# Graph attention over 100,000 edges: the targets' scores picked on VectorE instead of by TensorE matmuls

## The chip, the cores and the metric

One core of one Trainium2 chip runs the whole kernel in one launch. The metric is device microseconds of an execution. A core has TensorE (PE; its weight loads are listed as PEld), VectorE (DVE), ScalarE (ACT), GpSimd (POOL) and SyncE (SP), with queues of their own, that meet only at semaphores. SBUF is the on-chip memory, PSUM the accumulators that TensorE writes, and DRAM tensors are reached by DMA.

## The reference, cut to what matters

Four layers follow each other: a two-layer graph attention network (GAT), a feed-forward layer of experts, a graph layer with edge weights, and a batch feed-forward layer. The change touches the GAT alone, with 6250 nodes of 256 features and 100,000 edges that are sorted by their target `dst`:

```python
def gat_layer(x, W, a_l, a_r, b, src, dst, num_nodes):
    heads, d = a_l.shape
    z = (x @ W).reshape(num_nodes, heads, d)
    el = jnp.einsum('nhd,hd->nh', z, a_l)
    er = jnp.einsum('nhd,hd->nh', z, a_r)
    e = el[src] + er[dst]
    e = jnp.where(e > 0, e, NEG_SLOPE * e)
    m = jax.ops.segment_max(e, dst, num_segments=num_nodes)
    ex = jnp.exp(e - m[dst])
    s = jax.ops.segment_sum(ex, dst, num_segments=num_nodes)
    alpha = ex / s[dst]
    msg = z[src] * alpha[:, :, None]
    out = jax.ops.segment_sum(msg, dst, num_segments=num_nodes)
    return out + b[None, :, :]
```

The first layer has two heads of 128, the second one head of 256. `er[dst]`, the target's score for each edge, is what the change computes in another way.

## The kernel before

`plan_steps` prepares tables from the sorted targets. `attention_rows` ("rows1") makes the first layer's node table: each row has z, a column of ones, and the two scores `el` and `er` of each head; `er` is also stored alone, split into three bf16 parts whose sum is the f32 value (`split`). Then `edge_walk` runs twice: walk 1 with H = 2 heads, walk 2 with H = 1. Walk 1 also makes the second layer's node table as it goes along (`SecondRows`, whose `scale`, `turn`, `products`, `head`, `copy_out` and `split` are units of 128 nodes). The other layers follow; the third walk (`mean_walk`) gathers rows in the same manner.

A walk takes the edges in 98 steps of 1024 edges, 8 tiles of 128, and its engines go through the steps in 49 pairs. Edges lie on the 128 partitions. As targets are sorted, the 1024 edges of a step fall into a window of 80 nodes (`WIN`).

- GpSimd (`gather`, L605) fetches the source rows of one tile by one indirect DMA, whose 128 indices lie in SBUF (`idx`): 8 a step, 784 a walk. Buffers for four pairs are there, so gathers of a step wait for the TensorE products of the step eight before (`done8`) and for indices that ScalarE has copied (`copy_idx`, L619).
- SP (`load`) fetches, three pairs ahead, four things a step: `dstB`, the targets as int16 copied to 80 partitions; `erw`, the window's `er` parts; `R` and `rr`, which mark where segments begin and end. A load waits for the columns of the pair that had the buffers before (`cols4`).
- VectorE (`scores`): `spread` (L825) compares `dstB` with the window's node numbers and makes `S0T`, an 80 x 2048 bf16 one-hot, nodes on the partitions. `hot` (L832) makes `S0`, the one-hot with edges on the partitions, 128 x 8 x 80 f32, one a step. Then `maxima`: scans along the rows (L837, L838), a wait for TensorE to turn their ends (`turn_ends`, L719, L720), scans over tiles (L846, L848), a wait for `turn_ins` (L725, L726; L853 is behind it), two more scans (L855, L857). This finds per edge the largest `el` of its target's segment.
- TensorE (`columns`) then brings it all to edges on partitions in the PSUM tile `psC`: 16 bf16 matmuls of `S0T` and `erw` (L732), one for the window's first node (L734), two for ends (L735, L736) and a transpose (L737).
- VectorE (`weights`): `logits` (L863 to L875) sums the three parts and forms the scores; ScalarE's exponentials (L633) follow; `hots` (L887 in walk 1) and ScalarE's 16 scalings a pair (L642) weigh the one-hots, and TensorE (`products`, L753, L755) multiplies them with the gathered rows into the window's sums, which ScalarE copies out and stores to `agg` (`window`).

The order on each engine is written out by hand. In pair p TensorE does the products of pair p and, between their quarters, the turns for pair p + 2 and at the end its columns. VectorE does in one turn `weights` of pair p + 1, `split` of a node unit, `scores` of pair p + 2, `scale` of a node unit. `winx` and `Wp`, the second operands of L832 and L887, are kept in PSUM (`work`).

Of the kernel before, what the change touches and what calls it, by code (L numbers as in the profile page):

```python
# [28 lines left out]
NT, CT = 112, 4  # L29
# [74 lines left out]
def plan_steps(nc, io, keep, dram):  # L104


    with Phase(nc, "plan") as ph:
# [4 lines left out]
        dst16 = ph.sb("dst16", [GROUPS, per, TILE], I16)  # L112
# [42 lines left out]
        def _(sp):  # L155
# [19 lines left out]
            sp.dma_start(dram["dst16"], dst16[:, :, :].rearrange("p r e -> p (r e)")).then_inc(stored, 16)  # L175
            sp.dma_start(dram["rr"], rr[:, :, :, :].rearrange("p c h r -> p (c h r)")).then_inc(stored, 16)
            sp.wait_ge(stored, 128)
# [27 lines left out]
        def _(dve):  # L205
# [71 lines left out]
            dve.tensor_copy(dst16[:, :, :], dst[:, :, 1:TILE + 1])  # L277
# [49 lines left out]
class SecondRows:  # L327
# [3 lines left out]
    def __init__(self, ph, io, keep, dram):  # L331
# [11 lines left out]
        self.parts = [ph.sb(f"n_parts{k}", [TILE, 3], BF16) for k in range(2)]  # L343
        self.r1, self.r2 = ph.sb("n_r1", [TILE, 1]), ph.sb("n_r2", [TILE, 1])
# [103 lines left out]
    def split(self, dve, v, k):  # L448
        dve.wait_ge(self.z_copied1, v + 2)
        er = self.z[k][:, D + 2:D + 3]  # L450
        p = [self.parts[k][:, q:q + 1] for q in range(3)]
        dve.tensor_copy(p[0], er)
        dve.drain()
        dve.tensor_tensor(self.r1[:, :], er, p[0], ALU.subtract)
        dve.drain()
        dve.tensor_copy(p[1], self.r1[:, :])
        dve.drain()
        dve.tensor_tensor(self.r2[:, :], self.r1[:, :], p[1], ALU.subtract)
        dve.drain()
        dve.tensor_copy(p[2], self.r2[:, :])  # L460
        dve.drain().then_inc(self.er_done, 1)
# [3 lines left out]
def edge_walk(nc, keep, dram, name, table, heads, nodes=None):  # L465
# [9 lines left out]
    er_rows = dram["er2"] if H == 2 else dram["er1"]  # L475
    agg = dram["agg"]
    with Phase(nc, name) as ph:
# [17 lines left out]
        S0T = ph.sb("hotT", [WIN, PT * TILE], BF16)  # L495
# [2096 lines left out]
```

## Time and profile before

| what | value |
|---|---|
| median of 3 runs | 4553.75 us (4549.86 to 4556.52) |
| the profiled execution, its own time | 4552.49 us |
| its span, first to last instruction | 4550.5 us |
| mean granted TensorE clock | 0.792 of full speed |
| busy: PE / PEld / DVE / ACT / POOL | 2937.8 / 2038.0 / 1619.3 / 1500.8 / 2628.1 us |
| packets, volume of DMA | 391524, 620.03 MB |

Busy times are shares of the whole span and average over stages that have different limits; each stage has to be read by itself. Idle time is listed with what ended it; "issue" is a wait for nothing that the profile shows. Working of GpSimd on an indirect DMA is the making of its descriptors; the rows land later.

### The profile page before, as it was taken

How to read it: one execution, taken by the hardware profiler on the slowest of the kernel's cores; microseconds unless marked ns; L12 is line 12 of the kernel's file. 1: busy time of each engine (PE TensorE's matmuls, PEld its weight loads, DVE VectorE, ACT ScalarE, POOL GpSimd, SP SyncE). 2: the span in 40 equal slices, each digit the busy share in tenths (PEclk: the TensorE clock that was granted, in tenths of full speed). 3: DMA queues.
4: the chain of work that ended last, by engine and by line, in shares of the span. 5: the costliest groups of instructions: out<-in, count | busy, mean ns of one | idle time of the engine just before them, and what ended most of it. 6: DMA issues, size and time to landing. Idle time of an engine off the chain costs nothing. (4 is left out here: it accounts for less than half of the span.)

```text
span 4550.5 us, 69119 instructions
## 1 busy us (share of the span) xinstructions
PE 2937.8 (65%) x15198; PEld 2038.0 (45%) x15198; DVE 1619.3 (36%) x5541; ACT 1500.8 (33%) x4807; POOL 2628.1 (58%) x2732
## 2 busy tenths in 40 slices
PE   3257677676635565566644799913766766763999
PEld 2145555555513333333333688812443434442666
DVE  5244444444322322322267322153233233223222
ACT  2133333333312323323210133313455555552233
POOL 1277777777367777777631354525777777770221
PEclk9677777778757777777755999956888888885999
DMA  6357777777444545454443466675555555552111
GB/s 172 88 134 146 141 149 144 144 146 143 90 117 131 131 129 130 130 129 131 114 134 97 136 217 220 223 227 167 147 148 145 146 148 146 146 146 59 51 55 54
DMA packets 391524, 620.03 MB, mean 136 GB/s; under 512 B 109112, under 2 KB 265436, under 8 KB 390754
## 3 DMA queue, kind: packets, MB, share of 16 engines
q0 software_dynamic: 136000, 386.29, 34.6%
q1 hardware_dynamic: 219234, 193.92, 15.4%
q10 hardware_dynamic: 36160, 38.56, 2.8%
q14 instruction: 105, 0.86, 0.1%
q8 instruction: 25, 0.41, 0.0%
HBM read 510.91 MB, written 107.58 MB: 136 GB/s over the span
## 5 line engine op out<-in xcount | busy, mean ns | idle before, releaser
L755 PE MATMUL walk_ps_part<-walk_rows,walk_whot 128*80 128x129 f32 (+1 forms) x4704 | 1018.7, 361 | 0.0
L605 POOL DMA_INDIRECT walk_rows<-z_one_head,walk_idx x784 | 751.2, 958 | 317.6 <-issue 232.3
L605 POOL DMA_INDIRECT walk_rows<-z_two_heads,walk_idx x784 | 750.9, 958 | 306.7 <-issue 234.1
L1892 POOL DMA_INDIRECT walk_rows<-h,walk_idx x784 | 744.2, 949 | 268.5 <-issue 237.6
L755 PEld LDWEIGHTS walk_ps_part<-walk_rows,walk_whot 128*80 128x80 f32 x4704 | 680.1, 175 | 212.8 <-issue 149.4
L2038 PE MATMUL walk_ps_part<-walk_rows,walk_whot 128*80 128x257 f32 x1568 | 512.7, 466 | 318.2 <-DMA walk_rows<-h,walk_idx 311.4
L713 PE MATMUL walk_ps_row_scores<-keep_ident,walk_rows 128*32 128x128 f32 (+1 forms) x98 | 36.5, 372 | 796.2 <-DMA walk_rows<-z_one_head,walk_idx 426.2
L2038 PEld LDWEIGHTS walk_ps_part<-walk_rows,walk_whot 128*80 128x80 f32 x1568 | 264.8, 184 | 497.8 <-issue 462.4
L642 ACT ACTIVATE walk_whot<-walk_hot,walk_w 128x80 f32<-128x80 f32 x1568 | 405.7, 347 | 20.8 <-ACT walk_w L633 20.8
L713 PEld LDWEIGHTS walk_ps_row_scores<-keep_ident,walk_rows 128*32 128x32 f32 (+1 forms) x98 | 9.9, 101 | 826.8 <-issue 826.8
L651 ACT ACTIVATE walk_window<-walk_ps_part 80x258 f32<-80x258 f32 (+1 forms) x196 | 74.9, 382 | 775.3 <-PE walk_ps_part L755 723.3
L1616 PE MATMUL exp_ps_hid<-exp_hT,exp_w 128*128 128x256 f32 x864 | 220.2, 388 | 10.1 <-DMA exp_b<-in_ffn_b 8.5
L1608 PE MATMUL exp_ps_y<-exp_w,exp_g 128*128 128x256 f32 x864 | 222.3, 380 | 0.0
L1560 POOL DMA_INDIRECT y_tokens<-exp_y,exp_home x108 | 106.1, 983 | 184.4 <-DVE exp_y L1648 167.6
L1919 ACT ACTIVATE walk_whot<-walk_hot,walk_weight 128x80 f32<-128x80 f32 x784 | 206.8, 349 | 0.0
L1589 ACT ACTIVATE exp_g<-exp_ps_hid,exp_b 128x256 f32<-128x256 f32 x216 | 102.2, 473 | 297.2 <-PE exp_ps_hid L1616 297.2
L2424 PE MATMUL ffn_ps_hid<-keep_acc,ffn_w 128*128 (+1 forms) x416 | 185.6, 574 | 15.5 <-DVEq L2455 15.5
L2434 PE MATMUL ffn_ps_out<-ffn_w,ffn_g 128*128 128x256 f32 x784 | 185.6, 381 | 3.1 <-ACT ffn_g L2397 2.4
L1616 PEld LDWEIGHTS exp_ps_hid<-exp_hT,exp_w 128*128 128x128 f32 x864 | 160.9, 191 | 50.0 <-DVE exp_hT L1638 28.9
L2379 POOL DMA_DIRECT2D ffn_h<-h x13 | 9.7, 748 | 291.9 <-DVEq L2483 187.4
L2434 PEld LDWEIGHTS ffn_ps_out<-ffn_w,ffn_g 128*128 128x128 f32 x784 | 149.1, 191 | 59.7 <-issue 40.9
L1608 PEld LDWEIGHTS exp_ps_y<-exp_w,exp_g 128*128 128x128 f32 x864 | 158.0, 191 | 22.5
(381 smaller groups left out, 4404.6 us busy)
## 6 DMA issues: line engine op xcount, KB each, us to landing
exp_w<-in_ffn_W SPq DMA_DIRECT2D x108, 512.0 KB
walk_dstB<-dst SPq DMA_DIRECT2D x208, 160.0 KB
agg<-walk_window ACTq DMA_DIRECT2D x198, 80.3 KB
walk_rows<-z_two_heads,walk_idx POOLq DMA_INDIRECT x784
walk_rows<-z_one_head,walk_idx POOLq DMA_INDIRECT x784
comb_ya<-y_tokens POOLq DMA_DIRECT2D x28, 448.0 KB
walk_rows<-h,walk_idx POOLq DMA_INDIRECT x784
agg<-walk_window ACTq DMA_DIRECT2D x99, 80.6 KB
```

Source lines behind the costliest of these rows:

```text
L605: pool.indirect_dma_start(out=Z[k // 2][:, k % 2 * GROUP_TILES + t, :], out_offset=None, in_=table, in_offset=bass.IndirectOffsetOnAxis(ap ...
L642: last = act.activation(S[k % HOTS][:, H - 1, t, :], S0[k % HOTS][:, t, :], ACT.Copy, scale=w[:, H - 1, col:col + 1])
L755: last = pe.matmul(P[k % 2][0:WIN, cols], S[k % HOTS][:, h, t, :], Z[k // 2][:, k % 2 * GROUP_TILES + t, h * HS:h * HS + HW], start=t == 0 ...
L1560: pool.indirect_dma_start(out=dram["ys"], out_offset=bass.IndirectOffsetOnAxis(ap=home[k][:, t:t + 1], axis=0), in_=y[k][:, t, :], in_offs ...
L1589: act.activation(g[k][:, hc, :], psH[hc % 2][:, 0:BLOCK], ACT.Gelu, bias=b1[k][:, hc:hc + 1]) \
L1608: last = pe.matmul(psY[k][t][:, 0:D], g[k][:, hc, t * 128:(t + 1) * 128], W2[k][:, hc, :], start=hc == 0, stop=hc == HC - 1)
L1616: last = pe.matmul(psH[hc % 2][:, 0:BLOCK], W1[k][:, hf, hc * 128:(hc + 1) * 128], hT[k][:, hf, :], start=hf == 0, stop=hf == HALVES - 1)
L1892: pool.indirect_dma_start(out=Z[k // 2][:, k % 2 * GROUP_TILES + t, :], out_offset=None, in_=table, in_offset=bass.IndirectOffsetOnAxis(ap ...
L1919: last = act.activation(S[k % HOTS][:, t, :], S0[k % HOTS][:, t, :], ACT.Copy, scale=weight[k][:, t:t + 1])
L2038: last = pe.matmul(P[k % 2][0:WIN, 0:HW], S[k % HOTS][:, t, :], Z[k // 2][:, k % 2 * GROUP_TILES + t, :], start=t == 0, stop=t == GROUP_TI ...
L2424: last = pe.matmul(psH[u % 2][:, 0:tiles * TILE], W1[:, q, hf, hc * 128:(hc + 1) * 128], acc[:, hf, bass.ds(c * FCH, tiles * TILE)], start ...
L2434: last = pe.matmul(psO[t][:, 0:D], g[u % 2][:, t * TILE:(t + 1) * TILE], W2[:, q, hc, :], start=u == 0, stop=u == UNITS - 1)
```

## The change

`S0T`, `dstB`, the three bf16 parts and everything that makes them go: `dst16` in the plan, `spread`, both `split`s with the exception of one copy in rows1, and the bf16 matmuls of `columns`. `er` is stored as f32. SP loads per step `erB`, the window's 80 scores of each head, copied to all 128 partitions. `targets` multiplies the one-hot `S0` with it, both from SBUF, and sums over the window: a product and a reduction for each step and head. `maxima` is cut in three, `scan_el`, `carries` and `scan_maxima`; the two `hot`s come behind `scan_el`, and the two steps' `targets` behind `carries` and behind `scan_maxima`. The load's wait is now counted up by `logits` on VectorE (`inputs_used4`), the unit's store waits for ScalarE's copy (`z_copied1`) and no longer for `split`. `foremost` and `ends` lie in one tile, so that one matmul takes both.

```diff
-            sp.dma_start(dram["dst16"], dst16[:, :, :].rearrange("p r e -> p (r e)")).then_inc(stored, 16)
...
-            dve.tensor_copy(dst16[:, :, :], dst[:, :, 1:TILE + 1])
...
     def store(self, sp, v, k, row):
-        sp.wait_ge(self.er_done, v + 1)
+        sp.wait_ge(self.z_copied1, v + 2)
...
-        sp.dma_start(self.erd[bass.ds(row, TILE), :], self.parts[k][:, :]).then_inc(self.landed[k], 16)
+        sp.dma_start(self.erd[bass.ds(row, TILE), :], self.z[k][:, D + 2:D + 3]).then_inc(self.landed[k], 16)
...
-        dstB = [ph.sb(f"dstB{k}", [WIN, PT * TILE], I16) for k in range(INS)]
-        erw = [ph.sb(f"erw{k}", [WIN, 2, 3 * H], BF16) for k in range(INS)]
+        erB = [ph.sb(f"erB{k}", [128, 2, WIN, H]) for k in range(INS)]
+        picked = ph.sb("picked", [128, GROUP_TILES, WIN])
...
-                sp.wait_ge(cols4, p + 1)
+                sp.wait_ge(inputs_used4, p + 1)
...
-                    sp.dma_start(dstB[q][:, j * GE:(j + 1) * GE], dram["dst16"][one, :].to_broadcast([WIN, GE])) \
-                      .then_inc(inputs[q], 16)
-                    sp.dma_start(erw[q][:, j, :], er_rows[bass.ds(n0, WIN), :]).then_inc(inputs[q], 16)
+                    sp.dma_start(erB[q][:, j, :, :].rearrange("p n h -> p (n h)"),
+                                 er_line[:, bass.ds(n0 * H, WIN * H)].to_broadcast([128, WIN * H])).then_inc(inputs[q], 16)
...
-            def columns(p, q):
+            def columns(p):
                 pe.wait_ge(max_ready, p + 1)
-                for t in range(PT):
-                    pe.matmul(psC[:, t * 3 * H:(t + 1) * 3 * H], S0T[:, t * TILE:(t + 1) * TILE],
-                              erw[q][:, t // GROUP_TILES, :], start=True, stop=True)
-                pe.matmul(psC[:, F0:M0], onesb[:, :], erw[q][0:1, 0, :], start=True, stop=True)
-                pe.matmul(psC[:, X0:X0 + H], ones[:, :], ends[:, 0, :], start=True, stop=True)
-                pe.matmul(psC[:, X0 + H:X0 + 2 * H], ones[:, :], foremost[:, :], start=True, stop=True)
-                pe.transpose(psC[:, M0:X0], M[:, :], ident[0:ROWS, 0:ROWS]).then_inc(cols4, 1)
+                pe.matmul(psC[:, X0:X0 + 2 * H], ones[:, :], row_ends[:, 0:2, :].rearrange("o c h -> o (c h)"), start=True, stop=True)
+                pe.transpose(psC[:, 0:X0], M[:, :], ident[0:ROWS, 0:ROWS]).then_inc(cols, 1)
...
+            def targets(q, j, k):
+
+                wide = [128, GROUP_TILES, WIN]
+                for h in range(H):
+                    dve.tensor_tensor(picked[:, :, :], S0[k % HOTS][:, :, :], erB[q][:, j, :, h].unsqueeze(1).to_broadcast(wide), ALU.mult)
+                    dve.drain()
+                    dve.tensor_reduce(er[:, h, j * GROUP_TILES:(j + 1) * GROUP_TILES], picked[:, :, :], axis=AX.X, op=ALU.add)
+                    dve.drain()
...
             def scores(p, m, s, loaded):
 
-                spread(m % INS, s, loaded)
+                q = m % INS
+                dve.wait_ge(inputs[q], loaded)
+                scan_el(p, q)
                 hot(s, 2 * m % UNROLL)
                 hot(s + 1, (2 * m + 1) % UNROLL)
-                maxima(p, m % INS)
+                carries(p, q)
+                targets(q, 0, 2 * m % UNROLL)
+                scan_maxima(p, q)
+                targets(q, 1, (2 * m + 1) % UNROLL)
```

## Rows read from the trace of the kernel before

**Rows 1.** Page, costliest groups: busy us, mean ns, idle before and its releasers.

```profile
L605 POOL DMA_INDIRECT walk_rows<-z_one_head,walk_idx x784 | 751.2, 958 | 317.6 <-issue 232.3 <-ACT walk_idx L619 82.0 <-PE walk_ps_part L755 3.4
L605 POOL DMA_INDIRECT walk_rows<-z_two_heads,walk_idx x784 | 750.9, 958 | 306.7 <-issue 234.1 <-ACT walk_idx L619 68.7 <-PE walk_ps_part L755 4.0
```

**Rows 2.** Stages: stretch, length, then busy us of each engine; walks 1 and 2.

```profile
198.00:1188.00 990.00, 667.91 (x4988) 535.97 (x4988) 447.15 (x1669) 340.04 (x1333) 750.88 (x784) 0.77 0.70 142
...
1266.00:2257.00 991.00, 572.92 (x3052) 317.54 (x3052) 287.54 (x1012) 290.67 (x1106) 751.22 (x784) 0.74 0.50 130
```

**Rows 3.** GpSimd's waits, 240 to 1180 us: total us, times, longest.

```profile
POOL walk_rows L605 <- issue: 222.5, 730, 0.3
```

**Rows 4.** Walk 1's gathers by line: duration in ns, least, median, most.

```profile
L605 POOL DMA_INDIRECT walk_rows<-z_two_heads,walk_idx x784: 949/953/1212, 198.5 to 1187.1; - x196
```

**Rows 5.** TensorE's waits, 240 to 1180 us.

```profile
PE walk_ps_row_scores L713 <- DMA walk_rows<-z_two_heads,walk_idx: 289.7, 47, 15.5
```

**Rows 6.** Timeline around 704 us, VectorE and GpSimd: start, duration.

```profile
702.92 0.16 DVE L458 TENSOR_TENSOR walk_n_r<-walk_n_r,walk_n_parts 128x1 f32<-128x1 f32 x1
703.15 0.16 DVE L460 CAST walk_n_parts<-walk_n_r 128x1 bf16<-128x1 f32 x1
703.61 1.03 DVE L825 TENSOR_SCALAR walk_hotT<-walk_dstB,keep_nodeB 80x1024 bf16<-80x1024 int16 x2 [0.30 <-issue]
...
704.31 1.15 POOL L605 DMA_INDIRECT walk_rows<-z_two_heads,walk_idx  x1 [0.30 <-issue]
```

**Rows 7.** Timeline of the third walk at 3241, 3341 and 3422 us.

```profile
3241.37 0.47 DVE L2158 SCALAR_TENSOR_TENSOR walk_n_yn<-walk_n_y,walk_n_mv,walk_n_gamma 128x256 f32<-128x256 f32 x1
3241.64 1.02 POOL L1892 DMA_INDIRECT walk_rows<-h,walk_idx  x1 [0.30 <-issue]
...
3341.56 0.48 DVE L2162 SCALAR_TENSOR_TENSOR walk_n_x<-walk_n_yn,walk_n_rstd,walk_n_x2b 128x256 f32<-128x256 f32 x1
3341.70 1.16 POOL L1892 DMA_INDIRECT walk_rows<-h,walk_idx  x1 [0.30 <-issue]
...
3422.26 0.49 DVE L2158 SCALAR_TENSOR_TENSOR walk_n_yn<-walk_n_y,walk_n_mv,walk_n_gamma 128x256 f32<-128x256 f32 x1
3422.29 0.95 POOL L1892 DMA_INDIRECT walk_rows<-h,walk_idx  x1 [0.30 <-issue]
```

**Rows 8.** Timeline of walk 1 at 722 us.

```profile
721.87 0.81 DVE L887 TENSOR_TENSOR walk_whot<-walk_hot,walk_ps_work 128x640 f32<-128x640 f32 x1
722.12 0.95 POOL L605 DMA_INDIRECT walk_rows<-z_two_heads,walk_idx  x1 [0.30 <-issue]
```

**Rows 9.** Groups by line, whole span.

```profile
L1725 DVE TENSOR_TENSOR comb_y<-comb_ya 112x1024 f32<-112x1024 f32 x14 | 17.1, 1225 | 14.7 <-DMA comb_ya<-y_tokens 10.3 <-issue 4.4
...
L283 DVE TENSOR_REDUCE plan_rr<-plan_reset 98x8 f32<-98x1024 f32 x4 | 4.6, 1212 | 0.1
```

**Rows 10.** Groups by line, VectorE, 240 to 1180 us.

```profile
L825 DVE TENSOR_SCALAR walk_hotT<-walk_dstB,keep_nodeB 80x1024 bf16<-80x1024 int16 x92 | 42.4, 500 | 11.9 <-issue 11.5
...
L863 DVE TENSOR_REDUCE walk_er<-walk_ps_cols 128x34 f32<-128x102 f32 x46 | 12.2, 266 | 103.4 <-PE walk_ps_cols L737 103.4
L880 DVE TENSOR_SCALAR walk_carry<-walk_w,keep_carry 80x2 f32<-80x2 f32 x46 | 11.8, 255 | 50.0 <-ACT walk_w L633 50.0
...
L853 DVE COPY walk_gkc<-walk_ps_row_scores 32x2 f32<-32x2 f32 x47 | 6.9, 147 | 129.8 <-PE walk_ps_row_scores L726 120.9 <-issue 8.9
```

**Rows 11.** Timeline of SP's queue at walk 1's start.

```profile
185.01 0.33 SPq L559 DMA_DIRECT2D walk_dstB<-dst  x1
185.53 0.32 SPq L561 DMA_DIRECT2D walk_erw<-er_two_heads  x1
```

**Rows 12.** ScalarE's waits, 40 to 200 us.

```profile
ACT walk_idx L619 <- DMA walk_n_bcol<-in_b_gat: 49.7, 1, 49.7
```

**Rows 13.** Timeline of SP's queue in rows1.

```profile
107.85 0.32 SPq L1057 DMA_DIRECT2D z_two_heads<-rows_z  x1
...
113.37 0.32 SPq L1057 DMA_DIRECT2D z_two_heads<-rows_z  x1
```

More of the change, by code:

```diff
@@ L446, in scale @@
         dve.drain().then_inc(self.h_ready2, 1)
[L448 to L461, printed above, removed]
 def edge_walk(nc, keep, dram, name, table, heads, nodes=None):
@@ L474, in edge_walk @@
     ident = keep["ident"]
-    er_rows = dram["er2"] if H == 2 else dram["er1"]
+    er_line = dram["er2" if H == 2 else "er1"].rearrange("(o n) h -> o (n h)", o=1)
     agg = dram["agg"]
@@ L782, in pair @@
                 if turn is not None:
-                    columns(p + 2, b)
+                    columns(p + 2)
             for p in range(2):
@@ L788, in _ @@
                 turn_ins(p)
-                columns(p, p)
+                columns(p)
             with pe.Fori(0, rest) as i:
@@ L820, in _ @@
                 node.augment(dve)
-            def spread(q, s, loaded):
-                dve.wait_ge(inputs[q], loaded)
-                for j in range(2):
-                    dve.tensor_scalar(S0T[:, j * GE:(j + 1) * GE], dstB[q][:, j * GE:(j + 1) * GE],
-                                      keep["nodeB"][0:WIN, bass.ds(s + j, 1)], None, ALU.is_equal)
             def hot(s, k):
@@ L841, in maxima, with carries @@
                 dve.drain().then_inc(ends_ready, 1)
+            def carries(p, q):
                 dve.wait_ge(ends_turned, p + 1)
@@ L850, in maxima, with scan_maxima @@
                 dve.drain().then_inc(ins_ready, 1)
-                dve.tensor_tensor(foremost[:, :], ends[:, 0, :], begins[:, 0, :], ALU.max)
+                dve.tensor_tensor(foremost, ends[:, 0, :], begins[:, 0, :], ALU.max)
+            def scan_maxima(p, q):
                 dve.wait_ge(ins_turned, p + 1)
@@ L874, in logits @@
                 dve.drain()
-                dve.tensor_tensor(Dd[:, :, :], L[:, 1, :, :], L[:, 0, :, :], ALU.subtract).then_inc(x_ready, 1)
+                dve.tensor_tensor(Dd[:, :, 0:PT], L[:, 1, :, 0:PT], L[:, 0, :, 0:PT], ALU.subtract)
+                dve.tensor_tensor(Dd[:, :, PT], L[:, 0, :, PT], L[:, 1, :, PT], ALU.subtract)
+                dve.drain().then_inc(x_ready, 1)
             def hots(s, k, w):
@@ L903, in weights, with pair @@
                 hots(s + 1, (2 * m + 1) % UNROLL, W[m % 2])
-            def pair(p, m, s, half, turn, first):
+            def pair(p, m, s, half, turn):
                 weights(p + 1, m + 1, s + 2)
-                if node and not first:
-                    node.split(dve, p - 1, (m - 1) % 2)
                 if turn is not None:
@@ L920, in _ @@
             for m in range(PAIRS):
[L921 removed]
+                pair(m, m, 2 * m, (m + 1) // 2, LOADS * (1 + (m + 2) // INS))
             with dve.Fori(0, rest - 1) as i:
@@ L936, in _ @@
                     node.scale(dve, i * 2 + (u + 1), 0, i + (half + 1))
-                    node.split(dve, i * 2 + u, 1)
                     node.scale(dve, i * 2 + (u + 2), 1, i + (half + 1))
-                    node.split(dve, i * 2 + (u + 1), 0)
-                node.split(dve, left * 2 + u, 1)
 def pipeline(eng, *stages):
@@ L1020, in attention_rows @@
         z = [ph.sb(f"z{k}", [NT, CT, RW]) for k in range(2)]
-        parts = [ph.sb(f"parts{k}", [NT, CT, 3 * H], BF16) for k in range(2)]
-        r1 = ph.sb("r1", [NT, CT, H])
-        r2 = ph.sb("r2", [NT, CT, H])
-        zero = ph.sb("zero", [WIN, 3 * H], BF16)
+        parts = [ph.sb(f"parts{k}", [NT, CT, H]) for k in range(2)]
+        zero = ph.sb("zero", [WIN, H])
         x = [ph.sb(f"x{k}", [NT, CT, D]) for k in range(2)]
@@ L1157, in split @@
                 er = z[k][:, :, :].rearrange("p t (h w) -> p t h w", w=HS)[:, :, :, HS - 1]
-                p = [parts[k][:, :, q * H:(q + 1) * H] for q in range(3)]
-                dve.tensor_copy(p[0], er)
-                dve.drain()
-                dve.tensor_tensor(r1[:, :, :], er, p[0], ALU.subtract)
-                dve.drain()
-                dve.tensor_copy(p[1], r1[:, :, :])
-                dve.drain()
-                dve.tensor_tensor(r2[:, :, :], r1[:, :, :], p[1], ALU.subtract)
-                dve.drain()
-                dve.tensor_copy(p[2], r2[:, :, :])
+                dve.tensor_copy(parts[k][:, :, :], er)
                 dve.drain().then_inc(er_done, 1)
```

59 lines of the change are left out of this document (22 added, 37 removed).

## The prediction

> **What bounds the kernel now.** I began with the page's costliest groups [rows 1]. The two walks each issue 784 indirect gathers on GpSimd (L605), 751 us busy apiece. The stages [rows 2] show the same with the time around it: walk 1 holds its gathers in 990 us, walk 2 in 991 us, so the two make up 1981 of 4550 us, and in them VectorE is busy for 447 and 288 us only. GpSimd's idle time settles it: the wait list inside walk 1 [rows 3] has 730 stops of 0.30 us with "issue" as the reason, and outside the start-up TensorE is named for 3 or 4 us a walk in all [rows 1]. A gather costs 0.953 us (median, [rows 4]) plus 0.305 us (222.5 us over 730), so 1.258 us, and 784 of them are 986 us of the 990. The walks run at GpSimd's descriptor rate; nothing else is late. TensorE shows the other side: it waits 289.7 us over 47 pairs, 6.2 us a pair, for rows that have not landed [rows 5]. What the change does on VectorE and TensorE is therefore worth nothing by itself, in either direction, as long as it fits into a pair's 16 x 1.258 = 20.1 us. What matters is whether it touches the gathers.
>
> VectorE can touch them. The timeline around 704 us [rows 6] has a gather of 1.15 us instead of 0.95 us, and the `spread` comparison L825 had been running when it began. All of the lengthened gathers of both walks together are small: 750.9 + 751.2 us busy less 2 x 784 x 0.953 us leaves 7.7 us [rows 1, 4], and I count 7 of them to L825.
>
> The third walk has the operation that matters here. Its `scalar_tensor_tensor` instructions L2158 and L2162 read two whole tensors from SBUF. Where one of them is under way when a gather starts, the gather is late by what is left of it [rows 7]: L2162 began 0.14 us before the gather and ended 0.34 us into it, and the gather took 1.16 us, 0.21 more; L2158 beginning 0.27 us ahead, ending at 0.20, gave 1.02 us, 0.07 more. So a gather wants something about 0.13 us after its start, and gets it when the VectorE instruction ends. Where L2158 begins only 0.03 us ahead, the gather takes 0.95 us as always. I put the limit at 0.08 us ahead. The control is L887 [rows 8], 0.81 us long, a tensor product with one operand in PSUM: it began 0.25 us ahead of a gather that took 0.95 us.
>
> **The change part by part.**
>
> *Targets' scores on VectorE.* `targets` is a product of 128x640 f32 and a reduction of its result, per step and head: four of each per pair in walk 1, two in walk 2. Durations by size: a two-SBUF product of 1024 elements takes 1.225 us [rows 9], L887 of 640 takes 0.81 [rows 8], so about 0.82; a reduction of 1024 takes 1.21 us [rows 9], much like the product, so 0.81 at 640. Each drain adds 0.07 (L458 to L460, [rows 6]). Walk 1 gets 4 x 1.77 = 7.1 us a pair, walk 2 3.5 us. Removed on VectorE are L825 (2 x 0.50) and L863 (0.27) [rows 10], and the five small `split` instructions (5 x 0.16, [rows 6]). VectorE goes from 447/49 = 9.1 us busy a pair [rows 2] to about 13.6; with some 35 drains (2.5 us) and its wait for ScalarE's exponentials (L880, 50.0/46 = 1.1 us, [rows 10]) about 17.2, below 20.1. The first `targets` falls into the wait for `turn_ins` (L853, 129.8/47 = 2.8 us a pair), the second into the wait for the columns (L863, 103.4/46 = 2.2 us) [rows 10]; they overrun by 0.8 and 1.3 us in walk 1. What is late then is `logits`, the exponentials behind it and ScalarE's scaling, for the pair that TensorE takes up a whole pair later, where it has 6.2 us spare [rows 5]. Cover gone, each us over 20.1 would cost 49 us. The two `hot`s queue now behind `scan_el`'s wait for rows that have landed; ScalarE, which scales them, needs them a pair later.
>
> *What the products do to the gathers.* Both operands, `S0` and `erB`, are in SBUF. No product of that size with both there stands beside a gather in the trace. The bounds are L887 (holds nothing) and L2158/L2162 (hold to their end); I take the latter, since they share the number of SBUF tensors. A product of 0.82 us then delays a gather when it starts 0.68 to 0.08 us ahead: 0.60 of the 1.258 us cycle, 0.48 of all phases, by 0.30 us in the mean, so 0.14 us for a product at a random phase. The second product of a block starts 1.78 us after the first. If the first was hit, the next gather starts 1.258 us plus the delay later and the second product lies 0.16 us ahead of it whatever the first phase was: 0.52 us again. If the first missed, the second hits in 0.41 of all phases by 0.26 us. Second product: 0.48 x 0.52 + 0.41 x 0.26 = 0.35. A block of two: 0.49 us; walk 1 has two a pair, 0.98 x 49 = 48 us. Walk 2 has one product in each block, 0.28 x 49 = 14 us. Together +62 us, straight on the path. Ends: 0, and every product at 0.52 to 0.60 us, 4 x 0.56 x 49 + 2 x 0.60 x 49 = 169 us.
>
> The Trainium skill, page "SBUF — State Buffer", section "Who interferes with whom", has it that a VectorE instruction with two SBUF inputs contends with a GpSimd instruction that reads SBUF, and that a reduction never does; [rows 7] agree with the first half (0.21 us). The same section says that a probe saw `tensor_tensor` leave DMA alone, since descriptor generation needs the write side; by the first rule the +62 us stand, by the remark they would be nothing.
>
> *L825 gone:* -7 us, as above.
>
> *Loads.* SP issues three transfers a step instead of four (`erB` for `dstB` and `erw`). In the walks these run three pairs ahead and wait now for `logits` (a few us later than the columns); nothing queues on that. But at the start of walk 1 the eight steps' loads stand in front of the weights for which ScalarE waits (49.7 us) before it copies the first indices: one transfer follows the other in 0.52 us [rows 11, 12]. Eight times 0.52: -4 us. Walk 2 has no such wait: 0.
>
> *rows1.* Four of five `split` instructions go, 4 x 0.23 = 0.9 us for each of 14 chunks; a chunk's `split` stands in front of the layer norm of the chunk after the next, so at most every second counts, 7 us. SP issues a chunk's stores only when those of the chunk before have landed, 5.5 us apart [rows 13], so part of the stage goes at the stores' rate: between 0 and 7 us, I take -2.
>
> *Ends and plan.* Of the plan goes one cast under other waits and one store; at the end of walk 1 the last store of a unit goes out 5 x 0.23 = 1.2 us earlier, behind ScalarE's copy rather than behind `split`, while the last `logits` is about as much later. Between +3 and -4; I take -1. The 17 bf16 matmuls that `columns` loses go from an engine that waits [rows 5]: 0.
>
> Sum: 62 - 7 - 4 - 2 - 1 = +48 us on 4552.5 us (span 4550.5), so 4600.5; the median shown is 1.3 us above that execution: about 4602 us.
>
> **Rivals.**
> 1. *The product holds no gather*: a plain product of two SBUF tensors leaves GpSimd alone, as L887 does, and only the `scalar_tensor_tensor` form and L825 hold it. For: L887, a product of the same size, holds nothing [rows 8]. The Trainium skill's remark on the probe, in the section quoted above, is this case. Against: L887's second operand is in PSUM, and L2158 and L2162 have two SBUF tensors as the new product has [rows 7]. Then only the gains are left: 4552.5 - 14 + 1.3 = 4540 us, faster. The change is even where the 294 products lose 14/294 = 0.05 us each.
> 2. *Phases mostly miss.* VectorE's start after `carries` follows the landing of gathers, so the phase might sit in the free half. With under 20 us lost: 4540 to 4560 us. For: a pair's work starts behind the landing of gathers, so its phase repeats. Against: between them lie some 20 matmuls of TensorE, and walk 1's two products 1.78 us apart can't both sit outside 0.48 of the cycle for most phases.
> 3. *VectorE becomes the bound of walk 1*: 17.2 us plus whatever its own waits add. From 20.1 us a pair on it decides; at 22 us walk 1 costs 90 us more beside 14 in walk 2: 4552.5 + 90 + 14 - 14 + 1.3 = 4644 us, more beyond. Against: 2.9 us spare, and TensorE's waits [rows 5].
>
> **Numbers.** Forecast (gathers held, 4570 to 4640): 0.70. Rival 1: 0.14. Rival 2: 0.09, of it 0.03 faster, 0.04 the same, 0.02 slower. Rival 3: 0.07. A change of 0.2% (9 us) is about what can be told from none. Rival 1 is 0.13 faster and 0.01 the same (its small gains could fail). Faster: 0.13 + 0.03 = 0.16; same: 0.01 + 0.04 = 0.05; slower: 0.70 + 0.02 + 0.07 = 0.79. Range 4546 to 4655: it leaves out rival 1 and the far end of rival 3 and of the locked products; the forecast's own range is 4570 to 4640.
>
> **What would show it.** Right: GpSimd still 0.30 us behind "issue" before each gather; gathers with a mean near 1.02 us in walk 1 and 0.97 in walk 2, the lengthened ones beside the new product, never beside the reduction; walk 1 near 1033 us, walk 2 near 1001; walk 1's first gather 4 us sooner after the stage's begin. Wrong: a mean of 0.953 (rival 1), or gathers of usual length with GpSimd waiting for TensorE or ScalarE (rival 3).

## The result, and the profile after

The changed kernel takes 4660.92 us (median of 8 runs, 4657.08 to 4661.99) where the kernel before takes 4553.37 (8 runs): a ratio of 1.0235, with a 95% interval of 1.0224 to 1.0246. It is slower by 107.5 us; the forecast was 48. The profiled execution took 4660.11 us, its span is 4658.1.

| stretch (us) | before | after | difference | forecast |
|---|---|---|---|---|
| start to walk 1's first gather | 198.5 | 206.0 | +7.5 | -6 |
| walk 1, first gather to the end of the last | 989.6 | 1071.8 | +82.2 | +43 |
| from there to walk 2's first gather | 78.9 | 85.8 | +6.9 | -1 |
| walk 2, likewise | 989.9 | 1003.1 | +13.2 | +11 |
| the rest of the span | 2293.6 | 2291.3 | -2.3 | 0 |

The gathers' groups on the page, which answer to [rows 1], and the two stages as windows, which answer to [rows 2]:

```profile
L583 POOL DMA_INDIRECT walk_rows<-z_two_heads,walk_idx x784 | 833.2, 1063 | 300.6 <-issue 229.8
...
L583 POOL DMA_INDIRECT walk_rows<-z_one_head,walk_idx x784 | 764.5, 975 | 324.5 <-issue 238.3
```

```profile
206.00:1278.00 1072.00, 633.79 (x4076) 496.75 (x4076) 680.72 (x1717) 340.95 (x1319) 833.17 (x784) 0.75 0.67 124
1363.00:2367.00 1004.00, 527.82 (x2140) 276.29 (x2140) 392.87 (x1104) 290.57 (x1105) 764.49 (x784) 0.73 0.45 116
```

In walk 1 GpSimd is 82.3 us longer in the same 784 gathers and idles no longer than before. VectorE's 680.7 us are 13.9 a pair of the 21.9 that a pair now takes, so its load isn't the bound. The waits of 240 to 1180 us say the same: GpSimd's answer to [rows 3], TensorE's to [rows 5].

```profile
POOL walk_rows L583 <- issue: 201.2, 660, 0.3
POOL walk_rows L583 <- PE walk_ps_part L727: 4.6, 15, 0.3
...
PE walk_ps_row_scores L690 <- DMA walk_rows<-z_two_heads,walk_idx: 366.0, 43, 12.3
```

Each stop ahead of a gather is still 0.30 us, and TensorE waits 8.5 us a pair for rows where it waited 6.2. What has become longer is the gather itself. The timeline around 702 us, where [rows 6] stood, shows one pair's second, third and fourth product (L805) and the gathers (L583) beside them:

```profile
699.26 0.83 DVE L805 TENSOR_TENSOR walk_picked<-walk_hot,walk_erB 128x640 f32<-128x640 f32 x1
700.16 0.82 DVE L807 TENSOR_REDUCE walk_er<-walk_picked 128x8 f32<-128x640 f32 x1
...
702.42 0.83 DVE L805 TENSOR_TENSOR walk_picked<-walk_hot,walk_erB 128x640 f32<-128x640 f32 x1
...
704.22 0.82 DVE L805 TENSOR_TENSOR walk_picked<-walk_hot,walk_erB 128x640 f32<-128x640 f32 x1
...
699.55 1.36 POOL L583 DMA_INDIRECT walk_rows<-z_two_heads,walk_idx  x1 [0.30 <-issue]
701.22 0.95 POOL L583 DMA_INDIRECT walk_rows<-z_two_heads,walk_idx  x1 [0.30 <-issue]
702.47 1.60 POOL L583 DMA_INDIRECT walk_rows<-z_two_heads,walk_idx  x1 [0.30 <-issue]
704.38 1.50 POOL L583 DMA_INDIRECT walk_rows<-z_two_heads,walk_idx  x1 [0.30 <-issue]
706.18 0.95 POOL L583 DMA_INDIRECT walk_rows<-z_two_heads,walk_idx  x1 [0.30 <-ACT walk_idx L597]
```

The product that begins at 702.42 is under way when the gather begins at 702.47, and that gather takes 1.60 us in place of 0.95. The gather at 701.22 begins while no product runs and takes 0.95. The table takes walk 1's 192 products in this way, 48 at each place in a pair, each with the gather that follows its start; a hold is a gather's time over 0.95 us:

| product in the pair | gathers held | mean hold, us | median start ahead of a held gather, us | sum, us |
|---|---|---|---|---|
| first | 27 of 48 | 0.39 | 0.29 | 10.5 |
| second | 48 | 0.45 | 0.16 | 21.7 |
| third | 46 | 0.65 | 0.06 | 29.7 |
| fourth | 46 | 0.54 | 0.16 | 24.8 |

Reductions hold nothing: 13 gathers of the walk begin inside one, 0.13 us or more before its end, and none of them is lengthened. Two other gathers are lengthened, the walk's first two, by 0.13 us together.

The two smaller losses lie at stores. In the rows stage ahead of walk 1 SP's stores of z now come 7.4 us apart, where they came 6.6 us apart before (66.36 to 152.01 us, 14 stores, two of them in [rows 13]), and the first load of walk 1 goes out 11.5 us later. At the end of walk 1 the next walk's first VectorE instruction comes 8.9 us after the last one-head store; before, it was 6.4 us (1257.77 to 1264.16). SP's own wait for that store to land has grown from 4.4 to 6.9 us, and over all 52 such stores the median from issue to landing from 6.1 to 8.4 us. SP's queue, and that VectorE instruction, after:

```profile
66.73 0.39 SPq L1030 DMA_DIRECT2D z_two_heads<-rows_z  x1
...
162.85 0.32 SPq L1030 DMA_DIRECT2D z_two_heads<-rows_z  x1
...
171.63 0.40 SPq L538 DMA_DIRECT2D walk_erB<-er_two_heads  x1
...
1352.07 0.33 SPq L368 DMA_DIRECT2D er_one_head<-walk_n_z  x1
...
1360.98 0.17 DVE L781 MEMSET walk_ones<- 1x128 f32 x1 [13.89 <-PEq L78]
```

### The profile page after: what moved, and what is told of

Same layout as the page of the kernel before. It is cut to its first block and busy times, and to the rows that moved or that the text cites. A ratio compares the mean times of both kernels' runs of the same rounds, so it can differ in the third digit from the quotient of the medians.

```text
span 4658.1 us, 64894 instructions
## 1 busy us (share of the span) xinstructions
PE 2862.3 (61%) x13336; PEld 1958.9 (42%) x13336; DVE 1957.3 (42%) x5614; ACT 1506.2 (32%) x4807; POOL 2723.3 (58%) x2732
## 5 line engine op out<-in xcount | busy, mean ns | idle before, releaser
L583 POOL DMA_INDIRECT walk_rows<-z_two_heads,walk_idx x784 | 833.2, 1063 | 300.6 <-issue 229.8
L727 PE MATMUL walk_ps_part<-walk_rows,walk_whot 128*80 128x129 f32 (+1 forms) x4704 | 1004.6, 358 | 0.0
L583 POOL DMA_INDIRECT walk_rows<-z_one_head,walk_idx x784 | 764.5, 975 | 324.5 <-issue 238.3
L812 DVE TENSOR_TENSOR_SCAN walk_fmax<-walk_reset,walk_ps_row_scores 32x128 f32<-32x128 f32 (+1 forms) x98 | 39.9, 408 | 572.3 <-PE walk_ps_row_scores L690 572.3
L807 DVE TENSOR_REDUCE walk_er<-walk_picked 128x8 f32<-128x640 f32 x294 | 240.9, 820 | 22.6 <-issue 0.5
L805 DVE TENSOR_TENSOR walk_picked<-walk_hot,walk_erB 128x640 f32<-128x640 f32 x294 | 240.9, 819 | 19.3
L2116 DVE TENSOR_TENSOR walk_n_y<-walk_n_h,walk_ps_n_rows 128x256 f32<-128x256 f32 x52 | 21.9, 421 | 384.0 <-PE walk_ps_n_rows L2033 383.5
```

The costliest lines, as they stand in the source:

```text
L583: pool.indirect_dma_start(out=Z[k // 2][:, k % 2 * GROUP_TILES + t, :], out_offset=None, in_=table, in_offset=bass.IndirectOffsetOnAxis(ap ...
L727: last = pe.matmul(P[k % 2][0:WIN, cols], S[k % HOTS][:, h, t, :], Z[k // 2][:, k % 2 * GROUP_TILES + t, h * HS:h * HS + HW], start=t == 0 ...
L805: dve.tensor_tensor(picked[:, :, :], S0[k % HOTS][:, :, :], erB[q][:, j, :, h].unsqueeze(1).to_broadcast(wide), ALU.mult)
L807: dve.tensor_reduce(er[:, h, j * GROUP_TILES:(j + 1) * GROUP_TILES], picked[:, :, :], axis=AX.X, op=ALU.add)
```

## The experiments

They ran on several chips, on which the kernel before took 4566 to 4574 us, so wholes are compared by their ratio to the kernel before on the same chip; the kernel after has 1.0235.

**What holds the gathers.** *e1_psum* gives the product one operand in PSUM.

```diff
+        psE = ph.ps("targets", [128, 512])[:, 0:2 * WIN * H].rearrange("p (j n h) -> p j n h", j=2, h=H)
...
-  dve.tensor_tensor(picked[:, :, :], S0[k % HOTS][:, :, :], erB[q][:, j, :, h].unsqueeze(1).to_broadcast(wide), ALU.mult)
+  dve.tensor_tensor(picked[:, :, :], S0[k % HOTS][:, :, :], psE[:, j, :, h].unsqueeze(1).to_broadcast(wide), ALU.mult)
...
                 hot(s + 1, (2 * m + 1) % UNROLL)
+                dve.tensor_copy(psE[:, :, :, :], erB[q][:, :, :, :])
                 carries(p, q)
```

> Edit: the targets' scores of a pair are copied once into PSUM by VectorE (128x320, 0.4 us by half of the 0.82 us of a 128x640 instruction), and the products read them there; the one-hots stay in SBUF. Theory A, that gathers are held only by a product with both inputs in SBUF: walk 1's gathers fall from a mean of 1063 ns to 953 to 957 and the stage from 1072 us to 984 to 988; walk 2's from 975 to 954 and from 1003 to 986; the whole from 4661 to about 4556. Rival B, that any long VectorE instruction beside a gather holds it, or that VectorE's chain of steps sets the pace: walk 1 stays at about 1072 us and the whole at 4655 to 4670.

Measured: 4576.62 us, ratio 1.0022 (1.0012 to 1.0031). The gathers by line (least, median, most ns; first and last start):

```profile
L584 POOL DMA_INDIRECT walk_rows<-z_two_heads,walk_idx x784: 947/953/1035, 214.3 to 1199.2; - x196
L584 POOL DMA_INDIRECT walk_rows<-z_one_head,walk_idx x784: 949/953/962, 1292.8 to 2277.2; - x196
```

Not one gather is held by a product: walk 1 takes 985.8 us, walk 2 985.4, some 4 us less each than before the change, which is what L825 had cost. The products still start at the places that hold gathers in the kernel after:

```profile
609.17 0.82 DVE L806 TENSOR_TENSOR walk_picked<-walk_hot,walk_ps_targets 128x640 f32<-128x640 f32 x1
614.11 0.82 DVE L806 TENSOR_TENSOR walk_picked<-walk_hot,walk_ps_targets 128x640 f32<-128x640 f32 x1
...
609.23 0.96 POOL L584 DMA_INDIRECT walk_rows<-z_two_heads,walk_idx  x1 [0.30 <-issue]
614.26 0.95 POOL L584 DMA_INDIRECT walk_rows<-z_two_heads,walk_idx  x1 [0.30 <-issue]
```

In walk 1, 92 of them start 0.08 to 0.68 us ahead of a gather and 8 still closer, and none holds it; in the kernel after, 116 of 119 and 50 of 52 do. So theory A stands, and a shift of the products doesn't explain the gain. The whole is 10 us above the kernel before, since the first gather and the end of walk 1 stay late (214.3 us, and 92.7 us from walk 1's last gather to walk 2's first; in b_again below 209.9 and 82.2).

*e1_copy_only* makes the copy, while the products go on reading SBUF.

```diff
+                dve.tensor_copy(psE[:, :, :, :], erB[q][:, :, :, :])
                 carries(p, q)
```

> Edit: the same copy into PSUM is made, but the products go on reading the scores in SBUF. Theory A: products still hold gathers; the copy moves them by 0.4 us against the gathers, so the hold of each of the four changes, but walk 1's mean stays between 1000 and 1080 ns and the whole between 4600 and 4675. Rival C, that a shift of the products and not the place of their input is what helps: walk 1 comes down as far as with the input in PSUM, to about 985 us, and the whole to about 4556.

Measured: 4676.01 us, 1.0239 (1.0225 to 1.0253); walk 1 1072.7 us, the third product again 0.05 us ahead of a gather in the median. The copy by itself is no cure. It shifts the products little, though: it falls into VectorE's wait for TensorE ahead of the first one, which shrinks from 87.2 us over 45 pairs to 66.4 over 42 (240 us to the end of the walk). So this run doesn't try rival C, a shift; what excludes it is that e1_psum's products hold nothing at the same places.

*a_pause* moves only the third and fourth product.

```diff
                 scan_maxima(p, q)
+                dve.tensor_copy(pause[:, :], gkc[:, :])
+                dve.drain()
                 targets(q, 1, (2 * m + 1) % UNROLL)
```

> Edit to the kernel after: one small copy of VectorE to a scratch tile, with a drain (0.23 us by the spacing of such steps), ahead of the picks of a pair's second group. In the trace of the kernel after, the third product of a pair starts a median of 0.06 us ahead of a gather and holds it by 0.65 us. By the rule that only a product which starts ahead of a gather holds it, the third now starts 0.17 us behind the gather's start and holds nothing, and the fourth, 1.78 us later, starts 0.55 us ahead of the next and holds it by 0.27 - 0.13 = 0.14 us in place of 0.54: walk 1 about 48 x 1.0 = 48 us shorter, at about 1024 us, and the whole at about 4613 on the scale of 4661 (ratio 1.013). Rival F, that the products' phase is at random or sets itself anew so that the pause moves nothing on average: walk 1 within 10 us of 1072, ratio 1.021 to 1.027.

Measured: 4639.5 us, 1.0145 (1.0129 to 1.0160); walk 1 1025.9 us. Third products hold 2 gathers of 48; fourth ones start 0.56 us ahead and hold 0.16 us. One pair, third and fourth product and the gathers around them:

```profile
720.71 0.16 DVE L879 COPY walk_pause<-walk_gkc 32x2 f32<-32x2 f32 x1
720.94 0.83 DVE L806 TENSOR_TENSOR walk_picked<-walk_hot,walk_erB 128x640 f32<-128x640 f32 x1
...
722.74 0.83 DVE L806 TENSOR_TENSOR walk_picked<-walk_hot,walk_erB 128x640 f32<-128x640 f32 x1
...
720.77 0.96 POOL L584 DMA_INDIRECT walk_rows<-z_two_heads,walk_idx  x1 [0.30 <-issue]
722.03 0.95 POOL L584 DMA_INDIRECT walk_rows<-z_two_heads,walk_idx  x1 [0.30 <-issue]
723.29 1.10 POOL L584 DMA_INDIRECT walk_rows<-z_two_heads,walk_idx  x1 [0.30 <-issue]
```

A product that starts 0.17 us behind a gather's start leaves it alone; 0.23 us of added work a pair saves 46 us of walk 1. Here 62 gathers of walk 1 begin inside a reduction, 0.13 us or more before its end, and none is lengthened.

**The rows stage and the end of walk 1.** First theory (D): stores that are released sooner meet the loads of x. *e2_rows* puts the time back, *e3_both* adds that to e1_psum, *b_rows* takes it from the kernel before, which then keeps only the first bf16 part of each score there.

```diff
                 dve.tensor_copy(parts[k][:, :, :], er)
+                for t in range(4):
+                    dve.drain()
+                    dve.tensor_copy(pause[t % 2][:, :, :], er)
                 dve.drain().then_inc(er_done, 1)
```

> Edit: in the rows stage ahead of walk 1, VectorE makes four small copies to scratch tiles that nothing reads, with drains, between the copy of the targets' scores and the release of the store, in the place of the four steps that the change took out there (some 1 us per chunk). Theory D, that the stores, released 1 us sooner, meet the loads of x on the DMA engines: the stores come 6.6 us apart again in place of 7.4, walk 1's first gather starts at 194 to 198 us in place of 206, and the whole falls by 8 to 12 us to about 4651. Rival E, that the stores' new form (rows of 8 bytes of float32 in place of 12 of bf16) or the run itself makes the stage longer: the first gather stays at 205 to 208 us and the whole at 4660 to 4675.

> Edits of the two runs together: the products' scores in PSUM, and the four small copies in the rows stage. If A and D hold, the gains add: walk 1 at 984 to 988 us, its first gather at 194 to 198, the whole at about 4545, under the kernel before (4553). If only A holds: about 4556. If neither: 4655 to 4670.

```diff
                 dve.tensor_copy(p[0], er)
-                dve.drain()
-                dve.tensor_tensor(r1[:, :, :], er, p[0], ALU.subtract)
...
-                dve.tensor_copy(p[2], r2[:, :, :])
                 dve.drain().then_inc(er_done, 1)
```

> Edit to the kernel before: in the rows stage VectorE makes the first of its five steps on the targets' scores alone (the second and third bf16 parts stay zero, so the scores are rounded to bf16) and releases the store some 1 us sooner, as the kernel after does; the rest of the kernel is as before. Theory D (stores released sooner meet the loads of x): the first gather is 7 to 12 us later than in the kernel before on the same chip, and the whole 7 to 12 us longer (ratio 1.0015 to 1.0026). Rival E (the form of the stores, the place of the tables in memory, or the run): no change, ratio 0.999 to 1.001.

Measured: e2_rows 1.0251 (1.0237 to 1.0265), first gather at 215.5 us; e3_both 1.0024 (1.0013 to 1.0034), no better than e1_psum, 217.3 us; b_rows 0.9998 (0.9989 to 1.0007), 209.6 us. Theory D falls three times. *b_again*, the kernel before unchanged, gives the scale of that chip:

> The kernel before, unchanged, for its trace beside those of this chip, on which it was timed at 4567 us in place of 4553. If the rows stage of every kernel is longer on this chip, the stores come 7.0 us or more apart (6.6 in the trace shown) and the first gather starts later than 203 us in place of 198; if only the kernel after has the long rows stage, the stores come 6.5 to 6.8 us apart here too and the 13 us lie elsewhere.

Measured: 4566.9 us (one run); stores 7.16 us apart, first gather at 209.9 us. So the kernel before has the longer rows stage on this chip too. *a_layout* keeps all tables where they lay.

```diff
+        "dst16": scratch("dst16", [GROUPS, GE], I16),
         "z2": scratch("z_two_heads", [NP, AGG_W + 4]), "er2": scratch("er_two_heads", [NA, 2]),
+        "pad2": scratch("pad_two_heads", [NA, 1]),
...
+        "pad1": scratch("pad_one_head", [NODE_ROWS, 1], BF16),
```

> Edit to the kernel after: three tables in device memory that nothing uses, of the sizes that the change took away, so that all other tables lie where they lay before. If the place of the tables makes the rows stage and the stages' ends longer: first gather 7 to 11 us sooner than in the kernel after, the whole at a ratio of 1.020 to 1.022 to the kernel before. If not: a ratio of 1.0225 to 1.0255, as the kernel after has.

Measured: 1.0235 (1.0219 to 1.0252), stores 7.92 us apart: not the place. What was left is the form of the tables of targets' scores, whose rows had 12 and 6 bytes before and have 8 and 4 after. *e4_rows12*, on e1_psum:

```diff
-"er2": scratch("er_two_heads", [NA, 2]),
+"er2": scratch("er_two_heads", [NA, 3]),
...
-"er1": scratch("er_one_head", [NODE_ROWS, 1]),
+"er1": scratch("er_one_head", [NODE_ROWS, 3]),
...
-  sp.dma_start(self.erd[bass.ds(row, TILE), :], self.z[k][:, D + 2:D + 3]).then_inc(self.landed[k], 16)
+  sp.dma_start(self.erd[bass.ds(row, TILE), :], self.z[k][:, D:D + 3]).then_inc(self.landed[k], 16)
```

> Edit to the kernel with the picks' scores in PSUM (e1_psum): both tables of targets' scores have rows of three float32, 12 bytes, in place of 8 and 4; the walks load 120 KB per group in place of 80 and read one column or two of three. Theory G, that stores of such short rows land later: with 12 bytes a row, as the kernel before has in the rows stage, the stores of z come 0.5 to 0.7 us closer (7.2 to 7.4 us in place of 7.85), the first gather starts 7 to 10 us sooner than in e1_psum, and at the end of walk 1 the time from the last store of the one-head scores to the next walk's first VectorE instruction falls from 9.8 us to 6.4 to 7: a ratio of 0.999 to 1.001 in place of 1.0022. Rival H, that the length of the rows doesn't matter: pitch 7.8 to 8.1, 9.5 us, ratio 1.0015 to 1.004.

Measured: 4540.67 us, 0.9947 (0.9933 to 0.9960), better than expected: the first gather at 202.7 us, and 74.8 us from walk 1's last gather to walk 2's first in place of 92.7. First and last store of z, the last one-head store and the VectorE instruction behind it:

```profile
67.91 0.39 SPq L1033 DMA_DIRECT2D z_two_heads<-rows_z  x1
...
160.02 0.32 SPq L1033 DMA_DIRECT2D z_two_heads<-rows_z  x1
...
1256.55 0.33 SPq L368 DMA_DIRECT2D er_one_head<-walk_n_z  x1
...
1260.50 0.17 DVE L783 MEMSET walk_ones<- 1x128 f32 x1 [8.93 <-PEq L78]
```

The stores are 7.09 us apart, and 3.95 us pass at the end. Is it a piece's length, or how close in memory the pieces lie? *e8_pitch* stores short pieces at the wide pitch.

```diff
-  sp.dma_start(self.erd[bass.ds(row, TILE), :], self.z[k][:, D:D + 3]).then_inc(self.landed[k], 16)
+  sp.dma_start(self.erd[bass.ds(row, TILE), 2:3], self.z[k][:, D + 2:D + 3], allow_slow_non_contiguous=True).then_inc(self.landed[k], 16)
...
-  sp.dma_start(chunk_rows(erd, c), parts[k][:, :, :]).then_inc(store[k], 16)
+  sp.dma_start(chunk_rows(erd, c)[:, :, 0:H], parts[k][:, :, 0:H]).then_inc(store[k], 16)
```

> Edit to e4_rows12: the tables keep rows of 12 bytes, but a store writes only the 8 (rows stage) or 4 bytes (one-head scores) of a row that are used; the rest is zeroed once at the program's start (two more transfers there). If the length of a piece makes the store land late (theory G1): 9 to 10 us from the last store to the next walk's first VectorE instruction as with rows of 4 bytes, stores of z 7.8 to 8 us apart, ratio 1.000 to 1.003. If many pieces close together in memory do (G2): 4 us and 7.1 us as with rows of 12 bytes, ratio 0.994 to 0.997.

Measured: 4546.22 us, 0.9937 (0.9923 to 0.9950); stores 7.19 us apart; the end:

```profile
1257.77 0.33 SPq L370 DMA_DIRECT2D er_one_head<-walk_n_z  x1
...
1261.91 0.17 DVE L785 MEMSET walk_ones<- 1x128 f32 x1 [9.13 <-PEq L78]
```

That is 4.14 us for pieces of 4 bytes. The closeness counts, not the length:

| store of 128 one-head scores | pitch in memory | to the next VectorE instruction, us |
|---|---|---|
| e1_psum, 4 bytes | 4 | 9.8 (after: 8.9) |
| kernel before, 6 bytes | 6 | 6.4 (b_again: 6.75) |
| e4_rows12, 12 bytes | 12 | 3.95 |
| e8_pitch, 4 bytes | 12 | 4.1 |
| e6_er_row (below), all in one piece | - | 2.9 |

The Trainium skill's page "DMA: Bandwidth & Descriptors", section "Why small descriptors are slow (HBM only)", tells of a fixed overhead on each packet. The upper four stores have 128 pieces each and differ by 5.9 us, so a fixed cost per piece isn't what sets them apart here.

*a_rows12* makes the 12-byte rows alone, in the kernel after.

> Edit to the kernel after: rows of 12 bytes alone, the products still with both inputs in SBUF. If the two causes add, the gathers' holds stay (walk 1 at 1070 to 1074 us) and the rest falls as from e1_psum to e4_rows12, 0.75% of the time before: ratio 1.014 to 1.018 in place of 1.0235. If the short rows cost nothing without the other edit: 1.022 to 1.025.

Measured: 4691.54 us, 1.0258 (1.0244 to 1.0272). The stages recover (first gather at 205.3 us, 75.8 us between the walks), yet the whole is longer: walk 1 takes 1110.2 us. The edit changed the product, which now reads every third float:

```profile
L806 DVE TENSOR_TENSOR walk_picked<-walk_hot,walk_erB 128x640 f32<-128x640 f32 x164 | 167.7, 1022 | 11.2
```

In the kernel after it reads every second float in walk 1. It takes 1022 ns in place of 821, and the holds grew with it, from 0.45, 0.65 and 0.54 us for the second to fourth product to 0.70, 0.85 and 0.73. The expectation missed, but by the first mechanism: a hold lasts until the product ends.

**Better forms.** *e5_runs* is e1_psum with four consecutive nodes to a partition in the rows stage. *e6_er_row* adds to that: TensorE makes a unit's one-head scores as one row, which is stored in one piece.

```diff
+def runs_of_rows(ap, c):
+    return ap[bass.ds(c * CH, CH), :].rearrange("(p t) w -> p t w", p=NT)
...
-                    sp.dma_start(chunk_rows(table, c), z[k][:, :, :]).then_inc(store[k], 16)
-                    sp.dma_start(chunk_rows(erd, c), parts[k][:, :, :]).then_inc(store[k], 16)
+                    sp.dma_start(runs_of_rows(table, c), z[k][:, :, :]).then_inc(store[k], 16)
+                    sp.dma_start(runs_of_rows(erd, c), parts[k][:, :, :]).then_inc(store[k], 16)
```

> Edit to e1_psum: in the rows stage a partition holds four consecutive nodes in place of every 112th, so x is loaded in pieces of 4 KB (1 KB before), z stored in pieces of 4 KB (1 KB) and the targets' scores in pieces of 32 bytes (8). Theory G: the stores come closer than in the kernel before, 6.2 to 7.0 us apart on a chip where that has 7.2, the first gather 10 to 20 us sooner than in e1_psum, ratio 0.998 to 1.000. Rival H: only the larger pieces of x and z count, and if these don't either, pitch 7.8 to 8.1 and ratio 1.002.

```diff
+        for hf in range(HALVES):
+            last = pe.matmul(self.psZ[0:1, 384:384 + TILE], self.Waug[:, hf, D + 1:D + 2], self.hT[:, hf, :], start=hf == 0, stop=hf == HALVES - 1)
         last.then_inc(self.z_done1, 1)
...
+        act.activation(self.er_row[k][:, :], self.psZ[0:1, 384:384 + TILE], ACT.Copy)
```

> Edit to e5_runs: for each node unit in walk 1 TensorE also makes the targets' scores as one row (two products of 128 columns, some 0.4 us each), ScalarE copies that row, and the one-head scores are stored as one piece of 512 bytes in place of 128 pieces of 4. Theory G: from the last such store to the next walk's first VectorE instruction 6 us in place of 9.8, and the waits of the last windows for the store of the window ahead (6.7 us in e1_psum) go: 4 to 9 us under e5_runs. Rival H: as e5_runs within 2 us.

Measured: e5_runs 4545.18 us, 0.9950 (0.9936 to 0.9963), stores 5.73 us apart, first gather at 185.0 us. e6_er_row 4523.12 us, 0.9903 (0.9888 to 0.9918): 2.9 us at the end of walk 1, and 72.7 us between the walks where e5_runs has 89.8, so 17 us there (7.2 of them behind the last such store, 9.8 ahead of it) and 22 in the whole, where 4 to 9 were expected. This version beats both kernels: 43 us under the kernel before.

*e7_front*, an edit to e6_er_row, puts the picks in front of the maxima.

```diff
+                dve.tensor_copy(psE[:, :, :, :], erB[q][:, :, :, :])
+                hot(s, 2 * m % UNROLL)
+                hot(s + 1, (2 * m + 1) % UNROLL)
+                dve.drain()
+                targets(q, 0, 2 * m % UNROLL)
+                targets(q, 1, (2 * m + 1) % UNROLL)
                 scan_el(p, q)
-                hot(s, 2 * m % UNROLL)
-                hot(s + 1, (2 * m + 1) % UNROLL)
-                dve.tensor_copy(psE[:, :, :, :], erB[q][:, :, :, :])
                 carries(p, q)
-                targets(q, 0, 2 * m % UNROLL)
                 scan_maxima(p, q)
-                targets(q, 1, (2 * m + 1) % UNROLL)
```

> Edit to e6_er_row: the copy into PSUM, the one-hots and all four picks of a pair stand in front of the steps of the maxima in place of between them. In the walks GpSimd sets the pace, so walk 1 stays at 984 to 988 us; at the end of walk 1 and walk 2 the last pair's steps after its last gather lose the 3.6 to 7.2 us of picks, so that the time from walk 1's last gather to walk 2's first falls by 3 to 7 us against e6_er_row, and the whole by 4 to 10 us. Rival: the picks in front then wait for the one-hots' buffers and hold the maxima back, and gathers wait for rows to be used: walk 1 over 990 us, the whole longer than e6_er_row.

Measured: 4774.11 us, 1.0450 (1.0436 to 1.0464): the rival. Walk 1 takes 1216 us. Its window, and TensorE's and GpSimd's waits between 400 and 1000 us:

```profile
184.00:1400.00 1216.00, 654.92 (x4189) 485.12 (x4189) 692.45 (x1750) 338.39 (x1356) 746.66 (x784) 0.75 0.45 109
```

```profile
PE walk_ps_row_scores L701 <- DVEq L821: 271.6, 24, 11.5
...
POOL walk_rows L588 <- ACT walk_idx L602: 134.0, 24, 6.6
```

VectorE is busy for 692 us, as in e6_er_row (699), so its load isn't the bound. Its order is: TensorE waits 11.3 us a pair for the scan that now stands behind the picks, and its products, the windows and the next indices queue behind that wait. In walk 1 the placement between the steps is worth 230 us beside the one in front; walk 2, with two picks a pair in place of four, takes 985.3 us either way.

## Why the prediction was right or wrong

| term of the sum | forecast, us | measured, us |
|---|---|---|
| gathers held by the products, walk 1 | +48 | +86.0 (gathers over 0.953 us each) |
| the same, walk 2 | +14 | +17.3 |
| L825 gone | -7 | -8 (both walks of e1_psum against before) |
| fewer loads at walk 1's start | -4 | -4.0 (first load to first gather, 38.4 to 34.4) |
| rows1 | -2 | +12.1 (the stage's first issue to walk 1's first load) |
| ends and plan | -1 | +6.9 at the end of walk 1, -0.6 ahead of rows1 |

**Right:** the bound, the direction and what a hold is. A product with two SBUF tensors holds a gather that begins after it, to 0.13 us before its own end: 0.54 us at 0.16 us ahead is 0.82 - 0.16 - 0.13 = 0.53. By the Trainium skill's rule of two SBUF inputs (page "SBUF — State Buffer", section "Who interferes with whom") that was to be so. Walk 1 of e1_psum against e1_copy_only agrees: 985.8 against 1072.7 us. By the probe that the same section of the Trainium skill reports, `tensor_tensor` would have left these gathers alone. Here 167 of walk 1's 192 products held the indirect gather that followed, by up to 0.68 us, and the measurement decides. Reductions hold nothing, and VectorE has its time to spare.

**Right by luck:** walk 2 at 1003 us (forecast 1001). The forecast had each of a pair's two products hold 0.14 us at a random phase. In the trace neither is at random: the first starts 0.31 us ahead of a gather in the median and holds it in 46 of 48 pairs, by 0.36 us a pair, and the second starts 0.85 us ahead and holds 2 of 48. The two misses mostly cancel: 0.37 us a pair against 0.28.

**The step that failed first** is "A block of two: 0.49 us; walk 1 has two a pair", which gave the third product a phase at random. I had worked out that a held gather fixes the next product, 0.16 us ahead whatever the first phase was, and stopped there. The first product does come at random, as forecast (0.01 to 1.14 us ahead). But the same clock reaches the second block: behind a held gather the next ones begin 1.12 and 2.38 us after the product's end, and the third product begins 2.33 us after it, behind a reduction, a copy and two scans, whose times could be had from the trace before. It therefore starts 0.05 us ahead of a gather in nearly every pair and holds it for 0.65 us, and the fourth follows at 0.16. Per pair the four cost 0.22, 0.45, 0.62 and 0.52 us where the forecast had 0.14, 0.35, 0.14 and 0.35. a_pause shows that it hangs on this: 0.23 us more between the blocks cut walk 1's loss from 82 to 36 us.

**With it failed the limit "at 0.08 us ahead"**, taken from one gather of [rows 7] that began 0.03 us behind a VectorE instruction and wasn't held. For that operation the limit is right: in the third walk of both kernels twelve 128x256 `scalar_tensor_tensor`s start 0.01 to 0.06 us ahead of a gather and hold nothing, and one that starts 0.08 ahead holds it by 0.25 us (the kernel after):

```profile
3553.90 0.47 DVE L2122 SCALAR_TENSOR_TENSOR walk_n_yn<-walk_n_y,walk_n_mv,walk_n_gamma 128x256 f32<-128x256 f32 x1
3553.98 1.20 POOL L1856 DMA_INDIRECT walk_rows<-h,walk_idx  x1 [0.30 <-issue]
```

It doesn't carry over to the product, which grips sooner: in walk 1 the 47 products that start about 0.05 us ahead hold their gathers, by 0.65 us in the mean, and of all 52 that start less than 0.08 ahead 50 do. With the limit at 0.08 the third product would have held nothing, as it nearly does in a_pause. Why the two operations differ isn't shown.

**The second step that failed** is rows1 and the ends, costed at -2 and -1 us by what VectorE no longer does. VectorE's time in the rows stage is worth nothing (b_rows, e2_rows, e3_both). The stores behind it became slower, since the change packs the tables' rows closer, from 12 to 8 and from 6 to 4 bytes; e4_rows12 and e8_pitch take that away. I had counted the transfers, not their form. That the loads of x then land later is seen (VectorE waits 20.1 us for them between 60 and 160 us, not at all before); that they are slowed by those stores follows from e4_rows12, but what in the memory makes close pieces slow stays open.

The rivals fared thus: no hold (4540 us) and missed phases are excluded by the table of holds in walk 1, VectorE as the bound by the waits. e7_front shows that rival 3 exists in another form, by order and not by load.

## What to carry to other kernels

Where GpSimd's indirect gathers set the pace, keep one operand of every VectorE product beside them in PSUM; a copy of 0.48 us a pair bought 87 us of walk 1 (e1_copy_only to e1_psum). An instruction that follows a hold isn't at a random phase: once a hold has happened, work out from the rows' durations where each later instruction of the chain falls, and treat a result that lies within a few hundredths of a microsecond of the limit as two cases. A limit that was read from one operation is an assumption for another. Of a changed store, cost its form (pieces, pitch) as well as its place in the queue.

## What the runs showed of the hardware

- Stores of 128 short pieces land the later the closer the pieces lie in memory: 8.9 to 10.3 us at a pitch of 4 bytes, 6.4 to 6.9 at 6, 4 at 12, whether the piece has 4 or 12 bytes (from the issue to the first VectorE instruction that waits for it).
- A 128x640 float32 product takes 821 ns in the mean where its scores are read in SBUF at a stride of two floats (walk 1), 816 where they are contiguous (walk 2) and 1022 at a stride of three (a_rows12); from PSUM at a stride of two it takes 816 (walk 1 of e1_psum).
- A VectorE product with both operands in SBUF that starts 0.05 us ahead of an indirect gather holds it until 0.13 us before its own end (0.65 us); one that starts 0.17 us behind the gather's start doesn't, though it runs to the gather's end (a_pause). A 128x256 `scalar_tensor_tensor` with two SBUF operands that starts 0.01 to 0.06 us ahead holds nothing (12 of 12, third walk of both kernels).
